# A second Hadamard transform on the four quarters of the TensorE array

## What was changed

The blocks `b` are taken in pairs `k` and the tokens in halves `h`. A step `t = 2k + h` makes four products with 64x64 Hadamard blocks: weights from partitions 0 to 63 or 64 to 127, and output in partitions 0 to 63 or 64 to 127 of one of two banks, so that each uses its own quarter of the array. ScalarE evicts one bank (512 columns), VectorE the other. The rows of W2 are put in the matching order on the host. A block's down products wait for one of the two engines.

```diff
-            for b in range(64):
-                e.wait_ge(s_h64, b + 1)
-                e.activation(hp[:, b, :], pair[2 + b % 2][:, :], AF.Copy,
+            for t in range(64):
+                k, h = divmod(t, 2)
+                e.wait_ge(s_h64, 4 * t + 4)
+                e.activation(hp[:, 2 * k, h * 512:(h + 1) * 512], bank[4 + 2 * (t % 2)], AF.Copy,
                              scale=FWHT_SCALE).then_inc(s_h2e, 1)
...
+            for t in range(64):
+                k, h = divmod(t, 2)
+                e.wait_ge(s_h64, 4 * t + 4)
+                e.tensor_scalar_mul(hp[:, 2 * k + 1, h * 512:(h + 1) * 512],
+                                    bank[5 + 2 * (t % 2)], FWHT_SCALE).then_inc(s_h2d, 1)
...
-            def had64(b):
-                if b >= 2:
-                    e.wait_ge(s_h2e, b - 1)
-                for h in range(2):
-                    mm = e.matmul(bank[4 + 2 * (b % 2) + h], h64p[:, :], hp[:, b, h * 512:(h + 1) * 512],
-                                  start=True, stop=True)
-                mm.then_inc(s_h64, 1)
+            def had64(t):
+                k, h = divmod(t, 2)
+                if t >= 2:
+                    e.wait_ge(s_h2e, t - 1)
+                    e.wait_ge(s_h2d, t - 1)
+                bank_a = bank[4 + 2 * (t % 2)]
+                bank_b = bank[5 + 2 * (t % 2)]
+                cols = slice(h * 512, (h + 1) * 512)
+                lo, hi = slice(0, 64), slice(64, 128)
+                e.matmul(bank_a[lo, :], h64p[lo, 0:64], hp[lo, 2 * k, cols],
+                         start=True, stop=True).then_inc(s_h64, 1)
+                e.matmul(bank_b[lo, :], h64p[hi, 64:128], hp[hi, 2 * k + 1, cols],
+                         start=True, stop=True).then_inc(s_h64, 1)
+                e.matmul(bank_a[hi, :], h64p[lo, 0:64], hp[lo, 2 * k + 1, cols],
+                         start=True, stop=True).then_inc(s_h64, 1)
+                e.matmul(bank_b[hi, :], h64p[hi, 64:128], hp[hi, 2 * k, cols],
+                         start=True, stop=True).then_inc(s_h64, 1)
...
-                    if p == 0:
+                    if p == 0 and b % 2 == 0:
                         e.wait_ge(s_h2e, b + 1)
+                    if p == 0 and b % 2 == 1:
+                        e.wait_ge(s_h2d, b)
                     if p == 1 and b == 0:
                         e.wait_ge(s_h2e, 64)
+                        e.wait_ge(s_h2d, 64)
```

More of the change, by code:

```diff
@@ L164, in build_program @@
         s_h2e = sem("s_h2e")
+        s_h2d = sem("s_h2d")
         s_w2 = sems("s_w2_", 16)
@@ L744, in _hadamard, with _down_rows @@
     return h
+def _down_rows():
+    rows = np.empty((64, 128), dtype=np.int64)
+    a = np.arange(64) * 128
+    for k in range(32):
+        rows[2 * k, 0:64] = a + 2 * k
+        rows[2 * k, 64:128] = a + 2 * k + 1
+        rows[2 * k + 1, 0:64] = a + 64 + 2 * k + 1
+        rows[2 * k + 1, 64:128] = a + 64 + 2 * k
+    return rows
 def prep_inputs(L0_attn_hidden_states, L0_attn_Wq, L0_attn_Wk, L0_attn_Wv,
@@ L767, in prep_inputs @@
         "w2H": np.ascontiguousarray(
-            w2T.reshape(64, 2, 16, 4, 4, 512).transpose(4, 2, 1, 0, 3, 5).reshape(64, 128, 4 * 512)),
+            w2T[_down_rows()].reshape(16, 4, 128, 4, 512).transpose(3, 0, 2, 1, 4).reshape(64, 128, 4 * 512)),
         "idt": np.eye(128, dtype=ml_dtypes.bfloat16),
```

## What the kernel has to compute

```python
x = x + attention(layernorm(x))            # x: (2, 4096, 2048)
def ffn(x, W1, W2, W3):                    # of layernorm(x); hidden width 8192
    hidden = silu(x @ W1.T) * (x @ W3.T)
    hidden = fwht(hidden)                  # Walsh-Hadamard over 8192, scaled by 1/sqrt(8192)
    return hidden @ W2.T
x = x + ffn(...)
```

## Baseline

| | |
|---|---|
| time, median of 3 runs | 2102.14 us (2101.77 to 2102.56) |
| the profiled execution's own time | 2102.24 us |
| its span, slowest core | 2100.7 us |
| TensorE busy | 1957.2 us, 93% |
| VectorE / ScalarE busy | 364.2 us / 402.2 us |
| transform products (L696), matmuls recorded | x125, 379 ns median, first at 1618.5, last at 1706.5 us |
| 1660 to 1680 us: TensorE / ScalarE / VectorE busy | 19.90 / 14.88 / 0.00 us, granted clock 1.00 |

### Profiler output for the unedited kernel

The page is one execution under the profiler, slowest core; times in us unless marked ns, Lnnn a source line. Parts: engine busy times, 40 slices in busy tenths (PEclk is TensorE's granted clock), DMA queues, the critical chain, the costliest instruction groups (busy, mean ns, idle before and its releaser), DMA issues.

```text
span 2100.7 us, 23477 instructions; the slowest of 8 cores (2095.0 to 2100.7 us)
## 1 busy us (share of the span) xinstructions
PE 1957.2 (93%) x9187; PEld 906.5 (43%) x9368; DVE 364.2 (17%) x523; ACT 402.2 (19%) x588; POOL 136.7 (7%) x249
## 2 busy tenths in 40 slices
PE   3555999999999999999999999999996999999999
PEld 2333444444444444444444444444442344444444
DVE  6663170500044101010010100100100000000000
ACT  4664303111111211111111111111111730000000
POOL 4000000000100000000000000000001001010100
PEclk8666999999999999999999999999998999999999
DMA  9920000845272688777777877877879238192740
GB/s 147 159 27 1 1 1 1 147 92 107 50 192 116 77 100 96 96 90 91 99 88 90 99 88 91 99 91 89 97 94 109 48 81 160 44 167 70 129 108 25
DMA packets 69865, 186.71 MB, mean 89 GB/s; under 512 B 7680, under 2 KB 24064, under 8 KB 67200
## 3 DMA queue, kind: packets, MB, share of 16 engines
q0 software_dynamic: 47568, 134.76, 42.3%
q1 hardware_dynamic: 17584, 42.05, 16.4%
q10 hardware_dynamic: 4608, 8.39, 1.1%
HBM read 286.36 MB, written 16.78 MB: 144 GB/s over the span
## 4 chain that ended last, share of the span: by engine, by line
PE 91%; DMA 3%; issue 2%; ACT 2%; DVE 2%; POOL 0%; DVEq 0%; ACTq 0%; SPq 0%; POOLq 0%
PE pp L720 21%; PE pp L685 21%; PE pp L676 21%; PE pp L601 8%; PE pp L654 5%; PE pp L630 5%; PE pp L591 3%; PE pp L524 2%; PE pp L696 1%; PE pp L665 1%; DMA arena<-xT 1%; PE pp L514 1%; DVE bn L398 1%; ACT arena L302 1%; ACT arena L292 1%
## 5 line engine op out<-in xcount | busy, mean ns | idle before, releaser
L676 PE MATMUL pp<-arena 128*128 128x512 bf16 x2007 | 460.0, 379 | 2.2
L685 PE MATMUL pp<-arena 128*128 128x512 bf16 x2007 | 460.0, 379 | 2.2
L720 PE MATMUL pp<-arena 128*128 128x512 bf16 x2007 | 450.9, 380 | 3.1 <-ACT arena L380 0.7
L720 PEld LDWEIGHTS pp<-arena 128*128 128x128 bf16 x2048 | 196.3, 98 | 252.5 <-issue 25.9
L685 PEld LDWEIGHTS pp<-arena 128*128 128x128 bf16 x2048 | 200.4, 98 | 241.6
L676 PEld LDWEIGHTS pp<-arena 128*128 128x128 bf16 x2048 | 200.3, 98 | 241.4
L492 DVE TENSOR_TENSOR arena<-arena,pp 128x512 bf16<-128x512 bf16 x128 | 88.0, 687 | 821.0 <-PE pp L685 808.1
L362 ACT ACTIVATE arena<-pp 128x512 bf16<-128x512 f32 x128 | 76.4, 597 | 764.0 <-PE pp L676 745.5
L601 PE MATMUL pp<-arena 128*128 128x512 bf16 x751 | 166.6, 379 | 1.0 <-issue 0.2
L514 PE MATMUL pp<-idt_t,arena 128*128 128x128 bf16 x512 | 52.5, 289 | 94.1 <-ACT arena L292 76.5
L601 PEld LDWEIGHTS pp<-arena 128*128 128x128 bf16 x768 | 74.5, 98 | 91.6 <-issue 3.4
(11 more groups left out here) (57 smaller groups left out, 759.4 us busy)
## 6 DMA issues: line engine op xcount, KB each, us to landing
arena<-w1H POOLq DMA_DIRECT2D x64, 512.0 KB, 5.6
arena<-w3H POOLq DMA_DIRECT2D x64, 512.0 KB, 5.6
arena<-w2H POOLq DMA_DIRECT2D x64, 512.0 KB, 7.4
arena<-xT POOLq DMA_DIRECT2D x32, 512.0 KB, 51.2
arena<-arena SPq DMA_DIRECT2D x128, 128.0 KB, 9.7
arena<-wvH POOLq DMA_DIRECT2D x16, 512.0 KB, 5.2
arena<-woH POOLq DMA_DIRECT2D x4, 2048.0 KB, 25.2
arena<-xT SPq DMA_DIRECT2D x8, 1024.0 KB, 5.9
```

The lines of the kernel that those rows point to most:

```text
L676: mm = e.matmul(bank[u % 2], w1_sb[a % 4][:, c, :], y2[:, c, tt * 512:(tt + 1) * 512], start=(c == 0), stop=(c == 15))
L685: mm = e.matmul(bank[2 + u % 2], w3_sb[a % 4][:, c, :], y2[:, c, tt * 512:(tt + 1) * 512], start=(c == 0), stop=(c == 15))
L720: mm = e.matmul(bank[4 * (p % 2) + tc], hp[:, b, (4 * tg + tc) * 128:(4 * tg + tc + 1) * 128], w2_sb[q % 16][:, b % 4, :], start=(b == 0), ...
```

## Timing with the edit

The edit hardly moved the run time (-0.23%).

The changed kernel took 2097.12 us (median) against 2102.26 us for the kernel before: a ratio of 0.9977, 95% interval 0.9968 to 0.9986. It is faster by 0.23%, about 5 us. The medians include a few executions in which a die's granted clock was low; the ratio leaves them out.

What follows compares the result with a forecast made beforehand. With the ring broken, TensorE alone should bound the stretch: 0.86 + 0.215 + 0.1 + 0.24 = 1.415 us a step in place of 1.36, over 64 steps about 4 us more: 2106 us, range 2092 to 2126.

Steps and rivals of the forecast that it cites:

- The range's lower end: The strongest case for faster: quarters overlap fully, half the shape-change cost hides behind loads; 1.20 us a step, about 2092 us.
- The ring bounds the stretch, and halved evictions free it: Second transform inside the down projection's first pass, 64 steps: transform, eviction, down products, next transform set the pace; 0.07 us per step removed.
- The four quarters run together: In each step's transform, four quarter products run at once, needing about 0.215 us; in turn they would need 0.86 us.
- quarters in pairs or in turn: Slower cases for each step's transform: pairwise about 2120 us; strictly in turn 1.96 us a step, about 2141 us.
- Three further weight loads stagger the quarters by 0.1 us: In each step's quarter products, three further weight loads add 0.1 us of stagger, an estimate.
- Changing the array's shape there and back costs 0.24 us: Around each step's quarters, switching the array's shape there and back costs about 0.24 us, taken from the 64-row scores.

## Looking back

### Why the prediction was wrong

The forecast was slower by about 4 us (2106 us), with 2092 to 2126 us as the range; measured was 2097.12 us against 2102.26 us, faster by 0.23%. The range held the time; the direction was wrong. The range's lower end rested on half the price of the change of shape being hidden, which did not happen (0.235 us of 0.24 were paid).

**The main cause.** The kernel is faster because the eviction of a step's transform is no longer in the way. Before, one ScalarE instruction of 1.02 us evicted 1024 columns, and a ring of transform, eviction, down products and next transform set the pace: 2.71 us for two steps, against 2.58 us of work for TensorE. With ScalarE and VectorE side by side the eviction takes 0.60 and 0.69 us and the ring has slack. With the split eviction alone, and the full 128x128 products kept, the kernel took 2097.62 us (ratio 0.9977, as for the whole change) and a step 1.295 us. With the quarters alone, evicted by ScalarE, it took 2100.83 us (ratio 0.9995, not told from 1) and a step 1.36 us, as before. That the halves must go to two engines is not shown: in the split eviction alone the down products of this pass waited for ScalarE's 512 columns only, and ScalarE evicting both halves in two instructions was not run.

- *The ring bounds the stretch, and halved evictions free it.* Right: the forecast took 0.07 us a step for this (1.36 to 1.29 us), and a step measured 1.295 us with the split eviction alone. The eviction held the pace already with full products. The Trainium skill (TensorEngine Tiling (Array Packing), PSUM Bottleneck) warns that emptying PSUM can become the limit of a tiled TensorE and advises to use both ScalarE and VectorE for it. The runs agree: with the quarters the kernel took 2097.12 us with both engines and 2100.83 us with ScalarE alone.
- *The four quarters run together.* Right: they start within 0.01 us of one another, and a second group of four follows after 0.24 us, close to one full product's 0.215 us, in place of two. The forecasts for quarters in pairs or in turn (2120 and 2141 us) are out.
- *Three further weight loads stagger the quarters by 0.1 us.* **This is the step that failed.** The estimate had no row behind it. The loads of the four quarters (0.10 us each) start within 0.01 us of each other too, so the term is 0.01 us. It was the term that turned the sum: with it a step came to 1.415 us, slower than the 1.36 of before; without it the same sum gives 0.86 + 0.215 + 0.24 = 1.315 us, and the trace has 1.31. Over 64 steps the 0.09 us are about 6 of the 9 us between forecast and measurement.
- *Changing the array's shape there and back costs 0.24 us.* Right: 0.235 us of each step is not work, and with the change made once for two steps, two steps fell from 2.62 to 2.39 us and the kernel to 2091.36 us (ratio 0.9946). This cost is why the quarters, which save 0.215 us a step, give nothing of their own: 1.31 us a step with them, 1.295 us without.
- *What the sum left out.* The trace shows 3.2 us between the first and the last step, all of it in the 59 steps at a granted clock of 1.00, at 0.05 us each. A further 0.7 us comes behind it, where the last block's down products no longer wait for the last long eviction. The remaining 1.0 us lies ahead of the stretch: on the slowest core the first transform started at 1617.5 us in place of 1618.5. It waits there for the DMA that stores the first transform's results, which the change doesn't touch. The slowest cores of the three kernels run besides started it at 1617.3 to 1617.7 us as well; but the eight cores of one execution start it up to 5.4 us apart (1613.1 to 1618.5 us in the kernel before), and there is one profile of each kernel. Whether that 1 us belongs to the change stays open.

### What to carry to other kernels

Before counting an engine's saved work, follow the ring that it stands in: here the quarters with the long eviction gained nothing, and the shorter eviction with the full products gained all. A packed product is worth what it saves (0.215 us a step here) less the price of changing the array's shape (0.235 us), so group packed products before going back: two groups in a row took 6.5 us more off this kernel. And in a sum whose balance is 0.05 us a step, a guessed term of 0.1 us decides the sign: find a row for it, or give both directions the same chance.

### What the runs showed of the hardware

- Four products on the four quarters of the array, with 64 rows, 64 columns and 512 columns streamed, start within 0.01 us of each other, weight loads included. With two groups in a row the second follows after 0.24 us; a single full product takes about 0.215 us. The quarters share rows of the array in pairs and columns in pairs, and the starts show no delay from it beyond 0.01 us.
- A change of the array's shape from 128x128 to 64x64 and back cost 0.235 us a time at a granted clock of 1.00 (the 2.4 GHz level). That is close to the 0.24 us that the scores with 64 rows and 128 columns gave in the kernel before; both are worked out with 0.215 us a product. At a granted clock of 0.50 (the 1.2 GHz level), where a full product takes 0.43 us, a step took 2.39 us, about 0.25 us beyond its work. TensorE's busy share doesn't show it: the changed kernel's TensorE is 20.00 us busy of 20 between 1660 and 1680 us, with 0.235 us of each 1.31 us lost.
